# Layer 0 of a four-layer graph network: its 104 edge batches cut into six groups in place of five

**Profiler page.** The page is one execution under the profiler, slowest core; times in us unless marked ns, Lnnn a source line. Parts: engine busy times, 40 slices in busy tenths (PEclk is TensorE's granted clock), DMA queues, the critical chain, the costliest instruction groups (busy, mean ns, idle before and its releaser), DMA issues. The chain is left out here.

```text
span 5787.6 us, 77694 instructions
## 1 busy us (share of the span) xinstructions
PE 4364.2 (75%) x14421; PEld 2712.8 (47%) x14421; DVE 4018.0 (69%) x13247; ACT 2502.5 (43%) x7551; POOL 3330.7 (58%) x3529
## 2 busy tenths in 40 slices
PE   4677788978899997888888546666666567777774
PEld 3355566665344443333333334444444345555553
DVE  5566666666322226666666778888888789999998
ACT  3266666777222220000000135555544466777673
POOL 3677776760000006777777347777776377777772
PEclk9799999999999996556566668777887768778777
DMA  7899777877444443333333124444443355555553
GB/s 236 308 327 282 218 257 232 257 243 203 131 145 145 145 146 116 105 106 105 106 105 106 59 66 112 113 113 113 112 113 101 100 157 160 161 161 160 160 159 112
DMA packets 537844, 904.66 MB, mean 156 GB/s; under 512 B 74646, under 2 KB 397047, under 8 KB 532290
## 3 DMA queue, kind: packets, MB, share of 16 engines
q0 software_dynamic: 162608, 464.27, 26.7%
q1 hardware_dynamic: 370222, 431.87, 24.4%
q10 hardware_dynamic: 4580, 4.01, 0.2%
HBM read 594.94 MB, written 308.81 MB: 156 GB/s over the span
## 5 line engine op out<-in xcount | busy, mean ns | idle before, releaser
L1420 POOL DMA_INDIRECT a_rows<-head_table,a_index x1664 | 1589.8, 955 | 533.0 <-issue 379.3
L1256 POOL DMA_INDIRECT e_rows<-msg_table,e_index x832 | 788.3, 947 | 1156.5 <-DVE e_index L1267 922.4
L1744 PE MATMUL a_psum<-a_rows,a_S 128*128 128x272 f32 (+1 forms) x3328 | 1211.2, 524 | 68.3 <-DVE agg L1639 67.4
L1319 PE MATMUL e_psum<-e_rows,e_S 128*128 128x256 f32 x1664 | 873.4, 641 | 183.0 <-DMA e_rows<-msg_table,e_index 111.8
L1220 POOL DMA_INDIRECT sorted<-e_sent,e_index x832 | 807.4, 970 | 335.5 <-issue 205.2
L1744 PEld LDWEIGHTS a_psum<-a_rows,a_S 128*128 128x128 f32 x3328 | 824.0, 264 | 282.5 <-DVE agg L1639 111.0
L1639 DVE TENSOR_TENSOR agg<-agg,a_psum 128x128 f32 (+2 forms) x3328 | 812.1, 284 | 79.0 <-PE a_psum L1744 59.4
L1319 PEld LDWEIGHTS e_psum<-e_rows,e_S 128*128 128x128 f32 x1664 | 389.6, 286 | 666.9 <-DMA e_rows<-msg_table,e_index 278.8
L1046 DVE TENSOR_TENSOR x<-x,e_pred 128x256 f32 x1072 | 450.6, 420 | 346.2 <-PE e_pred L1165 197.7
L737 PE MATMUL n_pm<-agg,n_hT 128*128 128x512 f32 x1568 | 687.6, 596 | 0.0
L1165 PE MATMUL e_pred<-e_back,e_S 128*128 128x256 f32 x2144 | 563.5, 401 | 58.0 <-issue 30.5
(11 more groups left out here) (291 smaller groups left out, 5906.9 us busy)
## 6 DMA issues: line engine op xcount, KB each, us to landing
e_back<-sorted SPq DMA_DIRECT2D x268, 520.0 KB, 4.9
msg_table<-n_msg SPq DMA_DIRECT2D x49, 2048.0 KB, 7.5
a_loc_row<-loc_step SPq DMA_DIRECT2D x104, 512.0 KB
e_loc_row<-loc_half SPq DMA_DIRECT2D x104, 256.0 KB
a_rows<-head_table,a_index POOLq DMA_INDIRECT x1664
sorted<-e_back SPq DMA_DIRECT2D x24, 1040.0 KB
sorted<-zero SPq DMA_DIRECT2D x24, 1040.0 KB
sorted<-s_zeros POOLq DMA_DIRECT2D x16, 1040.0 KB
```

What stands on the lines that cost most here:

```text
L1256: nc.gpsimd.indirect_dma_start(rows[:, u, g, :], None, t["msg_table"][:, :], bass.IndirectOffsetOnAxis(ap=index[:, u, g:g + 1], axis=0)).t ...
L1319: last = nc.tensor.matmul(p_sum[g // 2][:, g % 2, :], S[:, u % 2, g, :], rows[:, u, g, :], start=True, stop=True)
L1420: nc.gpsimd.indirect_dma_start(rows[:, u, g, 0:F + H], None, t["head_table"][:, :], bass.IndirectOffsetOnAxis(ap=index[:, u, g:g + 1], axi ...
L1744: nc.tensor.matmul(p_sum[g % 4][:, 0:WL], S[:, u, g, :], rows[:, u, g, 0:WL], start=True, stop=True).then_inc(s["sum_done"], 1)
```

**Timings so far.**

| what | value |
|---|---|
| time, median of 3 runs | 5788.78 us (5779.19 to 5791.53) |
| the profiled execution | 5789.41 us |
| its span | 5787.6 us |
| PE / PEld busy in the span | 4364.2 / 2712.8 us |
| DVE / ACT / POOL busy | 4018.0 / 2502.5 / 3330.7 us |
| first scatter pass of layer 0 (L1220) | 832 indirect DMAs |
| quads read back (L867) | 268 |

**Reference program.**

```python
h = jnp.maximum(_layernorm(x, axis=-1), 0.0)
x = x + _L0_gnn_ref(h, L0_gnn_weight, L0_gnn_bias, src, dst, edge_weight)

def _L0_gnn_ref(x, weight, bias, rows, cols, vals):
    support = jnp.matmul(x, weight)
    msgs = vals[:, None] * support[cols]
    out = jax.ops.segment_sum(msgs, rows, num_segments=x.shape[0])
    return out + bias
```

**Modification.** Only the list of group sizes is changed; everything else is derived from it. The number of batches stays 104.

```diff
-GROUPS = (10, 18, 26, 26, 24)
+GROUPS = (10, 20, 22, 21, 17, 14)
```

**Effect.** The kernel now needs 0.59% more time.

The changed kernel is slower: 5822.05 us median (5817.43 to 5827.26, 5 runs) against 5790.31 us of the kernel before on the same chip (5779.19 to 5799.37, 5 runs). The medians differ by 32 us; the ratio is 1.0059, with a 95% interval of 1.0045 to 1.0073, which is 26 to 42 us. The profiled execution took 5820.59 us with a span of 5818.6 us.

What follows compares the result with a forecast made beforehand. GpSimd's scatter was taken to pace layer 0's loop, with TensorE's added work exceeding its slack in the last two groups. Terms -54 +24 +6 +5 = -19 us, shaded to -14: 5775 us, range 5748 to 5806.

Steps and rivals of the forecast that it cites:

- The shorter tail: Behind layer 0's last scatter, 40 quads run instead of 60; at about 2.7 us each, 20 fewer save 54 us.
- The last 31 batches: Layer 0's two last groups: 1.3 us more TensorE work a batch, not hidden by GpSimd's slack; +12 to +40, say +24 us.
- The third group: In layer 0's edge loop, it goes from 1.85 to 2.36 quads a batch, most of it hidden; +6 us.
- One more turn: Between groups of layer 0, the scatter waits once more for the layout and for read-backs; +5 us.
- The fills: Sorted tables' fills go from 64 to 55 megabyte-sized stores, two more early, nine fewer in all; 0 us.
- The strongest rival: Layer 0's loop already TensorE- and ScalarE-bound: 32 moved quads +67 us or more, new turn +10; 5812 us; any slower end 0.20.

**Why the prediction was wrong.**

The change cut layer 0's 104 batches into six groups in place of five, with a short last one. I forecast 5775 us (5748 to 5806), 14 us faster. It took 5822 us, 32 us slower than the 5790 of before.

The main cause: the readback work that the shorter tail handed to the scatter loop was not hidden there, and most of what it cost went through VectorE. The loop grew from 1117 to 1200 us, while the tail shrank from 163 to 112. VectorE costs the loop time in two ways. It fills up: a quad's adds hold it for 2.1 us, so by a sum over its instructions a batch with three quads costs it about 9.9 us and one with four 12.0, against 10.1 us for GpSimd's eight scatters. The new group sizes put 2.6 to 3.8 quads on each batch from the third group on, where it was 2.0 to 2.9. And it makes others wait before it is full: in a group that prepares the next one, its count masks and the 6.4 us chain of the layout share it with the adds, and TensorE, in whose order the messages stand behind, waits. TensorE's idle time that ends with VectorE went from 89 to 149 us in the loop. With VectorE's adds cut from 256 to 8 columns and all matmuls kept, the loop of the changed kernel fell from 1200 to 1123 us and that idle time to 86. With half of the sum matmuls left out, the loop fell only to 1181, and that idle time rose to 237.

Point by point:

- The shorter tail, -54 us: it measured -51, at 2.8 us a quad.
- The last 31 batches, +24 us, at 11.0 to 11.9 us a batch: they took 379 us in place of 332, +47, or 12.2 us a batch. This is the step that failed most. I divided the quads by all batches of a group (3.2 and 3.3), but the first two carry none, so it was 3.6 and 3.8. I took GpSimd's own pace as 9.7 us a batch, where it is 10.1, so that there was less slack than I saw. The stretch from 1000 to 1275 us of the kernel before, from which I read the room, carries 2.7 quads a batch (I had 2.6) and is nearly all last group, which has no next group to prepare. And I read the room from TensorE's busy share there (90%) and GpSimd's idle time, and never summed VectorE, whose busy share of 71% leaves out its waits between adds and for the placing.
- The third group, +6 us, and nothing for the fourth: batches 30 to 72 took 36 us more. They carry 2.6 and 2.95 quads a batch while VectorE also prepares the next group. With the adds cut to 8 columns these batches took 451 us, less than the 466 of the kernel before.
- One more turn (the switch from one group to the next, with its buckets and its layout), +5 us: the two VectorE chains of a turn, executed twice in the kernel before, cost 3.8 us a turn, near to it at the old group sizes. But all turns grew dearer with more quads beside them: the two batches of each turn took 26 us over GpSimd's pace in four turns, where it was 10 us in three (the first turn aside). Part of that is the quads that these batches carry.
- The fills, 0: batches 0 to 29 took 319.9 us in both kernels.
- The strongest rival, that TensorE and ScalarE already bound the loop in every group and each of 32 moved quads costs 2.1 us or more, gave 5812 us. In size it was close (83/32 = 2.6 us a quad). As a rule for every group, and in the engines it named first, it was wrong: five groups with ten quads fewer ran in the same time (ratio 0.9999, 0.9990 to 1.0008).

What makes the sum positive: the change adds 12 padding quads, because every group rounds up by 12. Six groups with 268 quads, as many as before, were 16 us (give or take 11) faster than with 280 and still 19 us slower than the kernel before. Of these 19, a turn's chains at the old price explain about 4. The other 15 I can only argue: turns that cost more beside more quads, two more batches that carry no quads, and batches that are over three quads. Even group sizes (at most 3.06 quads a carrying batch) did not help: the loop became 29 us shorter and the tail, with 52 quads in place of 40, 29 us longer. So once batches are full, a quad costs 2.4 us inside and 2.4 to 2.8 behind, and moving it gains nothing. How the 15 us divide was not tested, nor what holds the 11.6 us that remain above three quads with the adds cut. TensorE needs about 10.9 us for such a batch even without a wait (an estimate from its timeline), and ScalarE runs through some of them without a gap. VectorE's waits for the read-back transfers to land also grew, from 26 to 50 us in the loop; whether they cost time was not tested either.

The Trainium skill's page "VectorE: DVE Perf Modes", section "The TRN2 errata — SBUF-src ops pay a fixed extra latency per instruction", has a float32 add of two tensors at (N + 151)/0.96 ns, measured there at 512 and 2048 columns. The traces agree at smaller sizes, to 1 and 2%: 420 ns at 256 columns (estimated by the formula, 424) and 162 ns at 8 (166). By that, as an estimate, over a third of each add is a fixed cost; no run here tried fewer, wider adds.

**What to carry to other kernels.**

Before work is moved from an exposed tail under a loop, sum every engine's occupied time for one iteration from the timeline, waits between dependent instructions included, and compare it with the pace setter. Here the pace setter needs 10.1 us, VectorE 9.9 with three quads and 12.0 with four, so quads are nearly free under the loop only while batches hold fewer than three, as in the last group of the kernel before (2.9 quads, 10.5 us). The sum is a floor and not the price: where other work waited on the same engine, batches with 2.6 quads already took 11.5 us. So look too at what stands in order behind the work that is added. Divide the moved work by the iterations that can carry it, and count what more, shorter groups add by rounding and by one more turn.

**What the runs showed of the hardware.**

- Halving the matmuls did not shorten the tail: TensorE's granted clock there went from 0.94 to 0.57 of full speed, near to the 1.2 GHz level, and it stayed busy for 87 of 114 us with 160 matmuls, where 320 had taken 91 of 112. What the engine was relieved of was mostly eaten by its clock.
- A scatter instruction holds GpSimd for 0.96 us (median) and, where it waits for nothing, starts every 1.27 us, in every kernel here. The Trainium skill, "Perfetto Trace Analysis", section "DMA Instruction — SWDGE (GPSIMD)", says that such a slice ends when the last descriptor is written, not when the data are moved. The trace agrees. In the kernel before, the last scatter of one batch ended at 342.47 us, and ScalarE's copy into the same buffer (L901), which waits until all eight have landed, began only at 348.77:

```profile
341.51 0.96 POOL L1220 DMA_INDIRECT sorted<-e_sent,e_index  x1 [0.30 <-issue]
348.77 0.20 ACT L901 COPY e_sent<-e_tag 128x8 f32<-128x8 f32 x1 [2.17 <-DMA sorted<-e_sent,e_index]
```
